# Third-attention probabilities normalised before their transposes, and head weights loaded by feature chunk, in a two-layer graph kernel on 8 cores

## The edit

In the second layer's attention each half of the exponentials (4 heads of a graph) is multiplied by its reciprocal sums on VectorE, in place, and TensorE transposes the result. The spreading of the reciprocals, their two transposes a graph, their copy and the multiplication at the output go; ScalarE copies the output out of PSUM instead. The head weights are loaded in three chunks of 344, 344 and 336 columns, the chunks of the feature products, and VectorE makes the low part of the first one. The adjacency and the constants are loaded by the queue of SyncE behind these and the first x parts, no longer by ScalarE's. Ten products of ones are left of 17. The order of the steps and the banks of the tiles are new in all tables.

```diff
...
         ("spread_a", (0, 1, 2, 3)),
-        ("features0", (4, 5, 11, 12, 13, 33, 37, 40)),
-        ("features1", (6, 7, 18, 19, 20, 21, 23, 65)),
-        ("features2", (8, 9, 10, 17, 30, 31, 32, 67)),
-        ("broadcast_r3", (135, 139, 149, 158, 163, 173, 180, 188)),
+        ("features0", (4, 7, 11, 12, 13, 19, 20, 56)),
+        ("features1", (5, 6, 8, 9, 10, 31, 52, 89)),
+        ("features2", (14, 15, 17, 21, 22, 23, 24, 58)),
...
-        ("spread_r3", (157, 162, 170, 178, 182, 191, 195, 200)),
-        ("rb_out", (163, 165, 173, 185, 186, 192, 201, 202)),
+        ("at_out", (163, 170, 175, 182, 184, 190, 192, 193)),
...
+        ("w_low0", (2,)),
-        ("max3a", (124, 141, 166, 179, 193, 203, 215, 226)),
-        ("max3b", (125, 142, 168, 180, 194, 204, 216, 228)),
-        ("recip3", (138, 151, 175, 190, 201, 210, 225, 234)),
-        ("at_norm", (160, 167, 189, 208, 209, 227, 238, 240)),
+        ("max3a", (91, 140, 153, 168, 186, 197, 212, 221)),
+        ("max3b", (92, 143, 154, 169, 187, 199, 214, 222)),
+        ("norm3a", (96, 146, 158, 174, 191, 203, 217, 225)),
+        ("norm3b", (101, 151, 163, 190, 195, 210, 223, 227)),
...
 FILL = {
-    ("spread_a", 0): 9,
-    ("features0", 0): 4,
-    ("features0", 1): 2,
-    ("features2", 0): 2,
+    ("spread_a", 0): 8,
+    ("features0", 0): 2,
 }
 
...
-        w_in = em_all[:, 0:2, :].rearrange("p i (h t o) -> p (i h) t o", h=GH // 2, t=KT)
+        w_in = em_all[:, 0:KT, :]
+        chunk = [slice(c * CW, min((c + 1) * CW, HF)) for c in range(CH)]
...
             load_x(0)
-            for h in range(GH):
-                sp.dma_start(w_in[:, h, :, :], w_heads[h]).then_inc(s_win[h], 16)
-                if h == 1:
+            for c, part in enumerate((w_chunk0, w_chunk1, w_chunk2)):
+                sp.dma_start(w_in[:, :, chunk[c]], part).then_inc(s_win[c], 16)
+                if c == 0:
                     load_x(1)
             load_x(2)
+            sp.dma_start(adj_i[:, :], adj).then_inc(s_adj, 16)
+            sp.dma_start(const[:, :], consts).then_inc(s_const_in, 16)
             load_x(3)
             sp.dma_start(wout[:, :, 0:F], w_out).then_inc(s_wout, 16)
...
-                heads = -(-min((c + 1) * CW, HF) // F)
-                pe.wait_ge(s_xhi, g + 1)
                 if g == 0:
-                    pe.wait_ge(s_whi, heads)
+                    pe.wait_ge(s_xhi, 1)
+                    pe.wait_ge(s_whi, c + 1)
                     if c == CH - 1:
                         pe.wait_ge(s_fold, 1)
+                else:
+                    pe.wait_ge(s_xsplit, g + 1)
                 dst = take(f"wh{c}", g)
                 cols = slice(c * CW, (c + 1) * CW)
                 hi, lo = xt_hi[g % R_XT], xt_lo[g % R_XT]
                 for k in range(KT):
                     mm(dst[:, 0:CW], hi[:, k, :], w_hi[:, k, cols], start=(k == 0), stop=False)
-                pe.wait_ge(s_xsplit, g + 1)
+                if g == 0:
+                    pe.wait_ge(s_xsplit, 1)
                 for k in range(KT):
                     mm(dst[:, 0:CW], lo[:, k, :], w_hi[:, k, cols], start=False, stop=False)
                 if g == 0:
-                    pe.wait_ge(s_wlo, heads)
+                    pe.wait_ge(s_wlo[c], 1)
                 for k in range(KT):
                     last = mm(dst[:, 0:CW], hi[:, k, :], w_lo[:, k, cols], start=False, stop=(k == KT - 1))
                 last.then_inc(s_whmm[c], 1)
...
             def transpose_p3(g, half):
-                pe.wait_ge(s_nb3, 2 * g + half + 1)
-                for r in (2 * half, 2 * half + 1):
-                    pe.wait_ge(*read_out(f"sc{r}", g))
+                pe.wait_ge(s_p3, 2 * g + half + 1)
                 dst = take(f"p3t{half}", g)
                 for c in range(4):
                     last = transpose(dst[:, c * N:(c + 1) * N], e3[g % R_E3][:, 4 * half + c, :], ident)
                 last.then_inc(s_p3tmm, 1)
-
-            def broadcast_r3(g):
-                pe.wait_ge(s_r3wide, g + 1)
-                dst = take("rb", g)
-                for t in range(KT):
-                    last = transpose(dst[:, t * N:(t + 1) * N],
-                                     r3_wide[g % R_AT][:, 4 * t:4 * t + 4, :].rearrange("p h d -> p (h d)"), ident)
-                last.then_inc(s_rbmm, 1)
...
-            def spread_r3(g):
-                act.wait_ge(s_r3, g + 1)
-                wait(act, s_rbmm, g - R_AT + 1)
-                activation(r3_wide[g % R_AT][:, :, :], per_head(r3[g][:, :], D), ACT.Copy).then_inc(s_r3wide, 1)
-
-            def rb_out(g):
-                act.wait_ge(s_rbmm, g + 1)
-                if g >= R_AT:
-                    act.wait_ge(*read_out("at", g - R_AT))
-                activation(rb[g % R_AT][:, :, :], split_tile("rb", g, KT), ACT.Copy).then_inc(bank_of("rb", g), 1)
+            def at_out(g):
+                act.wait_ge(s_atmm, g + 1)
+                wait(act, s_y3mm, g - R_AT + 1)
+                activation(at[g % R_AT][:, :, :], split_tile("at", g, KT), ACT.Copy).then_inc(bank_of("at", g), 1)
 
             act.dma_start(raw_a[:, :], a_heads).then_inc(s_a, 16)
...
+            def w_low0(_):
+                dve.wait_ge(s_whi, 1)
+                V.tensor_tensor(w_lo[:, :, chunk[0]], w_in[:, :, chunk[0]], w_hi[:, :, chunk[0]].bitcast(fp32),
+                                ALU.subtract).then_inc(s_wlo[0], 1)
...
-            def recip3(g):
-
-                for r in range(4):
+            def norm3(g, half):
+
+                part = slice(4 * half, 4 * half + 4)
+                for r in (2 * half, 2 * half + 1):
                     dve.wait_ge(*read_out(f"sc{r}", g))
-                V.reciprocal(r3[g][:, :], sum3[g][:, :]).then_inc(s_r3, 1)
+                V.reciprocal(r3[g][:, part], sum3[g][:, part]).then_inc(s_r3, 1)
+                dve.wait_ge(s_r3, 2 * g + half + 1)
+                V.tensor_tensor(e3[g % R_E3][:, part, :], e3[g % R_E3][:, part, :], per_head(r3[g][:, part]),
+                                ALU.mult).then_inc(s_p3, 1)
 
             def p3t_out1(g):
                 dve.wait_ge(s_p3tmm, 2 * g + 2)
                 wait(dve, s_atmm, g - R_P3T + 1)
                 V.tensor_copy(p3t[g % R_P3T][:, 4:8, :], split_tile("p3t1", g, 4)).then_inc(bank_of("p3t1", g), 1)
 
-            def at_norm(g):
-                dve.wait_ge(s_atmm, g + 1)
-                dve.wait_ge(*read_out("rb", g))
-                wait(dve, s_y3mm, g - R_AT + 1)
-                V.tensor_tensor(at[g % R_AT][:, :, :], split_tile("at", g, KT), rb[g % R_AT][:, :, :],
-                                ALU.mult).then_inc(bank_of("at", g), 1)
-
             def y3_add(g):
 
                 b = g % R_Y3
...
-            def w_heads_lo(h):
-                pool.wait_ge(s_whi, h + 1)
-                P.tensor_tensor(w_lo[:, :, h * F:(h + 1) * F], w_in[:, h, :, :],
-                                w_hi[:, :, h * F:(h + 1) * F].bitcast(fp32), ALU.subtract).then_inc(s_wlo, 1)
+            def w_low(c):
+                pool.wait_ge(s_whi, c + 1)
+                P.tensor_tensor(w_lo[:, :, chunk[c]], w_in[:, :, chunk[c]], w_hi[:, :, chunk[c]].bitcast(fp32),
+                                ALU.subtract).then_inc(s_wlo[c], 1)
```

More of the change, by code:

```diff
@@ L12 @@
         ("spread_a", (0, 1, 2, 3)),
[7 rows of a table removed]
-        ("features_out_a", (42, 45, 48, 70, 81, 87, 88, 106)),
-        ("features_out_b", (43, 46, 53, 71, 83, 91, 94, 108)),
[3 rows of a table removed]
[L25 to L30, removed]
[6 rows of a table removed]
-        ("out_projection", (153, 154, 157, 171, 174, 183, 190, 191)),
[7 rows of a table added]
@@ new lines @@
+        ("features_out_a", (34, 36, 49, 68, 81, 84, 106, 111)),
+        ("features_out_b", (35, 37, 50, 69, 82, 85, 108, 112)),
[3 rows of a table added]
+        ("transpose_gat", (60, 63, 70, 94, 102, 107, 121, 129)),
+        ("ffn_up", (66, 100, 109, 133)),
+        ("ffn_down", (72, 77, 104, 105, 116, 120, 136, 137)),
+        ("transpose_x1", (83, 87, 114, 115, 130, 135, 151, 152)),
+        ("queries", (92, 119, 140, 156)),
+        ("keys", (98, 123, 142, 159)),
[5 rows of a table added]
+        ("out_projection", (143, 153, 158, 168, 169, 178, 182, 183)),
@@ L38 @@
     ],
     "scalar": [
-        ("x_hi", (0, 3, 9, 10, 13, 14, 16, 30)),
-        ("w_heads_hi", (1, 2, 5, 6)),
[10 rows of a table removed]
-        ("wo_out", (61, 62, 73, 100, 113, 120, 124, 138)),
[3 rows of a table removed]
[L56 to L62, removed]
[4 rows of a table removed]
@@ L67 @@
-        ("rb_out", (163, 165, 173, 185, 186, 192, 201, 202)),
+        ("x_hi", (0, 2, 5, 6, 10, 19, 21, 24)),
+        ("w_heads_hi", (1, 3, 4)),
[5 rows of a table added]
+        ("attn_hi", (27, 29, 31)),
[5 rows of a table added]
+        ("wo_out", (51, 53, 71, 95, 111, 113, 138, 144)),
[3 rows of a table added]
+        ("exp_gat", (75, 79, 92, 120, 131, 134, 147, 153)),
+        ("gt_out", (84, 86, 96, 129, 133, 137, 151, 156)),
```

(101 more changed lines are left out.)

## The computation

```python
# layer 0: for the 4 heads, then once more for one head on their output
Wh = einsum('bnf,hfo->bhno', x, W)
e = leaky(f1[:, :, :, None] + f2[:, :, None, :])      # f1, f2: Wh times the halves of a
attn = softmax(where(adj > 0, e, -1e9), axis=-1)
h = elu(einsum('bhnm,bhmo->bhno', attn, Wh))
...
x = layernorm(x + layernorm(ffn(out) + out) * gamma + beta)
# layer 1
q, k, v = (split_heads(x @ w.T + b) for w, b in ...)  # 8 heads of 32
scores = where(adj == 0, -inf, einsum('bhqd,bhkd->bhqk', q, k) / sqrt(32))
attn = softmax(scores, axis=-1)
out = einsum('bhqk,bhkd->bhqd', attn, v)
x = layernorm(x + out @ Wo.T + bo)
```

## Baseline

| | before |
|---|---|
| median of 3 runs | 172.27 us (172.04 to 173.03) |
| the profiled execution | 171.6 us |
| its span on the slowest core | 170.0 us (169.1 to 170.0 over the cores) |
| TensorE busy | 158.7 us, 93% |
| TensorE weight loads | 134.7 us, 79% |
| VectorE busy | 109.4 us, 64% |
| ScalarE busy | 119.3 us, 70% |
| GpSimd busy | 40.3 us, 24% |
| chain that ended last | PE 75%, DVE 9%, issue 8%, ACT 3%, POOL 2% |

### Profiler output for the unedited kernel

How to read it: one execution, slowest core, us unless ns; L and a number is a source line. 1 busy time by engine, 2 the same in 40 slices (tenths; PEclk the granted TensorE clock), 3 DMA queues, 4 the chain that set the end, 5 groups by cost and what they waited for, 6 DMA issues and landing times.

```text
span 170.0 us, 4554 instructions; the slowest of 8 cores (169.1 to 170.0 us)
## 1 busy us (share of the span) xinstructions
PE 158.7 (93%) x1177; PEld 134.7 (79%) x1177; DVE 109.4 (64%) x336; ACT 119.3 (70%) x417; POOL 40.3 (24%) x59
## 2 busy tenths in 40 slices
PE   5998999999999999999999899999899999998770
PEld 2577999999888889898888789798779778786640
DVE  1697249952576246339804973797998895779673
ACT  3344688999999999686525936577929959948700
POOL 0335000000000250622230774444422121011002
PEclk9999999999999999999999999999999999999997
DMA  3999997000000000000000000000000002000101
GB/s 110 245 308 251 301 190 224 0 4 0 2 0 4 2 0 6 0 0 0 4 0 0 4 0 6 0 0 0 6 0 6 0 2 96 0 6 31 37 31 62
DMA packets 4888, 8.22 MB, mean 48 GB/s; under 512 B 448, under 2 KB 3072, under 8 KB 4736
## 3 DMA queue, kind: packets, MB, share of 16 engines
q1 hardware_dynamic: 4496, 7.73, 16.0%
q10 hardware_dynamic: 368, 0.20, 0.7%
HBM read 6.89 MB, written 1.05 MB: 47 GB/s over the span
## 4 chain that ended last, share of the span: by engine, by line
PE 75%; DVE 9%; issue 8%; ACT 3%; POOL 2%; ACTq 1%; DVEq 1%; POOLq 0%
PE psum L506 17%; PE psum L494 8%; PE psum L449 4%; PE psum L442 4%; PE psum L445 4%; PE psum L643 3%; PE psum L615 3%; PE psum L543 3%; PE psum L552 2%; PE psum L635 2%; PE psum L474 2%; PE psum L482 2%; PE psum L571 2%; PE psum L527 2%; PE psum L573 2%
## 5 line engine op out<-in xcount | busy, mean ns | idle before, releaser
L506 PE MATMUL psum<-wout,em_all 128*128 128x258 f32 x128 | 30.0, 382 | 0.5 <-DVE em_all L941 0.5
L506 PEld LDWEIGHTS psum<-wout,em_all 128*128 128x128 f32 x128 | 23.5, 190 | 3.8 <-issue 0.7
L1116 POOL TENSOR_TENSOR rstd<-ve,neg_half 128x1 f32<-128x1 f32 x24 | 14.1, 591 | 51.7 <-DVE ve L972 51.6
L808 ACT ACTIVATE e_all<-psum,nb 128x128 f32<-128x128 f32 x64 | 22.7, 385 | 4.2 <-DVE nb L1024 4.2
L494 PE MATMUL psum<-p1t,wh 128*128 128x128 f32 x128 | 15.7, 276 | 0.1
L494 PEld LDWEIGHTS psum<-p1t,wh 128*128 128x128 f32 x128 | 15.0, 192 | 0.8 <-issue 0.6
L684 ACT ACTIVATE wh<-psum 128x344 f32<-128x344 f32 x24 | 10.5, 468 | 6.3 <-PE psum L449 6.3
L941 DVE SCALAR_TENSOR_TENSOR em_all<-em_all,psum 128x512 f32<-128x512 f32 x16 | 10.6, 682 | 6.3 <-ACT em_all L723 6.2
L808 ACT ACTIVATION_READ_ACCUMULATOR e_all<-psum,nb 128x1 f32 x64 | 14.4, 225 | 0.0
L442 PE MATMUL psum<-w_hi,xt_hi 128*128 128x344 f32 x48 | 13.3, 358 | 0.0
L701 ACT ACTIVATE e<-e,nm 128x128 f32<-128x128 f32 x32 | 12.6, 437 | 0.0
(11 more groups left out here) (130 smaller groups left out, 402.4 us busy)
## 6 DMA issues: line engine op xcount, KB each, us to landing
em_all<-w_heads SPq DMA_DIRECT2D x4, 256.0 KB, 5.9
wout<-w_out SPq DMA_DIRECT2D x1, 1024.0 KB, 10.9
xn<-x SPq DMA_DIRECT2D x1, 1024.0 KB, 18.2
out<-fin SPq DMA_DIRECT2D x8, 128.0 KB, 1.7
ffn_w<-w_ffn SPq DMA_DIRECT2D x1, 768.0 KB, 12.5
xt<-x_t SPq DMA_DIRECT2D x1, 512.0 KB, 7.6
gt<-w_attn SPq DMA_DIRECT2D x2, 256.0 KB, 11.7
row<-rows SPq DMA_DIRECT2D x1, 384.0 KB, 15.7
```

Source lines behind the costliest of these rows:

```text
L506: last = mm(dst, em[g % R_EM][:, t, :], wout[:, t, :], start=(t == 0), stop=(t == HT - 1))
L808: last = activation(e3[g % R_E3][:, i, :], tile(f"sc{r}", g)[:, t * N:(t + 1) * N], ACT.Exp, bias=nb3[g][:, i:i + 1], accum_out=sum3[g][:, ...
L1116: P.tensor_tensor(rstd[i][g][:, :], ve[i][g][:, :], neg_half[:, :], ALU.pow).then_inc(s_rstd[i], 1)
```

## Expected

The prediction took TensorE to bound nearly the whole kernel. Its terms, -2.0 - 0.8 - 1.7 + 0.9 + 0.9, summed to -2.7 us, so 169.6 us, with a range of 167.0 to 173.0 us.

## On the chip

Slower: a run takes 2.3% more time than it did.

| | before | after |
|---|---|---|
| median of 6 runs each | 172.38 us | 190.59 us (176.15 to 191.40) |
| ratio, after over before | | 1.0234 (1.0185 to 1.0283), so about 176.4 us |
| the profiled execution | 171.6 us | 176.15 us |
| its span on the slowest core | 170.0 us | 174.4 us |
| TensorE busy | 158.7 us | 157.3 us |

In four of the six runs two to six of the cores ran at a granted clock near 0.84; the ratio leaves these runs out and rests on the other two, of 176.15 and 176.84 us. The changed kernel is slower by 2.3%, some 4.0 us (3.2 to 4.9 by the interval).

The account below looks back on a forecast made before the run.

Parts of the forecast that it names:

- The start gains 1.7 us: Kernel start: first product waits for one weight chunk, the low part comes earlier, seven fill products go; 1.7 us saved.
- Transposes and their waits, 2.8 us saved: Second layer, TensorE: 16 transposes of spread reciprocals removed, counted 2 us, and TensorE's waits for them, 0.8 us.
- VectorE and the tail, 1.8 us lost: Second layer: about 9 us more VectorE work, mostly fitting, charged 0.9 us; last graph's multiplication ahead of its transpose, 0.9 us.
- VectorE becomes the limit of the second layer: Second layer: added VectorE work and later tail cost 5.5 us against 4.5 gained, 173.3 us; slower by over 0.5%: 0.19.

## Looking back

### Why the prediction was wrong

The prediction forecast 2.7 us off and a range of 167.0 to 173.0 us; the kernel became 4.0 us slower, at about 176.4 us.

**The main cause, GpSimd's work beside VectorE's in the first layer, was not in the sum at all.** The step that failed is that the sum put the new order of the steps that the change does not touch at nothing; it cost 4 us. The new order moved the splitting of the three attention weights, ScalarE's rounding and GpSimd's subtraction, from 58 to 70 us up to 30 to 37 us. There GpSimd runs beside VectorE while VectorE multiplies the first graph's probabilities and folds the output weights. Five instructions of VectorE took 4.2 us longer than alone, the second graph's probabilities came late, TensorE on the slowest core stood idle for 0.76 and 2.99 us, and after the second pause ran at the low clock (0.78 us for a pair of 344-column products, 0.48 us at the full one). With only GpSimd's part held back until 43.8 us the kernel took 1.0001 of the time before (0.9964 to 1.0037); with ScalarE's part moved back too, 0.9993 (0.9962 to 1.0023). Either gives back the whole 4 us. The prediction read the start and the second layer and took the rest of the first layer as unchanged, though every table was new. What could have given the move away was ScalarE's table, where the three roundings went from places 75, 81 and 99 to 27, 29 and 31. GpSimd's own table had its subtractions right behind those of the head weights in both kernels; they came early because the roundings that they wait for did.

The rows show which instructions suffer. A multiplication with both inputs in SBUF went from 0.69 to 1.76 us and a fold with both inputs in SBUF from 0.42 to 1.49 us while GpSimd worked; the fold of the head weights, with one input in PSUM, took 0.42 us while GpSimd was at work on the low part of the head weights from 10.77 us. VectorE's slow instructions end about 0.3 to 0.6 us after GpSimd's (GpSimd to 32.17, 33.86, 34.72 and 36.14 us; VectorE to 32.72, 34.14, 35.01 and 36.42 us), as if each waited for the other's end. By the Trainium skill's page "SBUF — State Buffer", section "Who interferes with whom", a VectorE instruction with two SBUF inputs contends with a GpSimd instruction that reads SBUF, and one with at most one SBUF input, outside the two-port modes, does not; the trace agrees on both counts.

**"The start gains 1.7 us", from the chunked weights and fewer products of ones.** Wrong in sign. The first feature product did come earlier, at 8.40 against 9.31 us. But the premise, that four products of ones held the first product back, was read from one core: before, these took 1.89 us on the slowest core, but 1.04 us on the other seven, where the first product then still waited 0.25 to 0.77 us for weights. In the changed kernel TensorE then waited on its slowest core for the second chunk's high part (0.83 us) and low part (0.94 us), and the granted clock of 12 to 16 us fell to 0.64. By 30 us it had done 6 feature products more than the kernel before (at 0.16 us each, 0.96 us), and 12 transposes of 128 columns (0.11 us each) and two mask products (0.21 us each) less, 1.74 us: it was some 0.8 us behind, by this estimate. With nine more products of ones put in ahead of these waits, the clock of 12 to 20 us was 1.00 on all cores and the kernel took 1.4 us less. Even then hardly a lead was left: with the same start and the weights' splitting late as well, TensorE had done 12 feature products more by 30 us (1.92 us) and the same 1.74 us of other products less, a lead of 0.2 us. The products of ones taken away were not a cost to be saved. They filled waits and held the clock. By the Trainium skill's page "TensorE: Matmul & The Clock Gate", section "What's actually happening", a clock gate sets TensorE's rate by how busy TensorE has been recently. The trace agrees, with the granted clock at 0.64 behind these waits and at 1.00 where products of ones filled them.

**"Transposes and their waits, 2.8 us saved" and "VectorE and the tail, 1.8 us lost".** Together these come near what was measured, but neither is confirmed by itself. With the weights' splitting late and nine more products of ones at the start, the kernel took 0.9944 of the time before (0.9924 to 0.9964), 1.0 us less. The sum of those terms with 0.2 us for the start in place of 1.7 is -2.8 - 0.2 + 1.8 = -1.2 us. That this lies so close is partly luck, as the sum leaves out what the new order still cost in that kernel: from 30 to 60 us TensorE was busy for 28.6 of 30 us, against 30.0 before, a cost of up to 1.4 us. The cost on VectorE has a measured price: with the multiplication cut to one head of four, which takes 6.8 us of VectorE's work away, the time fell by 1.6 us in that kernel and by 1.7 us in the changed one, so about a quarter of the added work reaches the end. The 2.8 us saved were not run by themselves. What the difference leaves for them also holds everything else that the new order changed, so their size stays open.

**"VectorE becomes the limit of the second layer", the strongest way to the other side.** The direction came true and the mechanism did not make it. VectorE was 19.16 of 20 us busy from 130 to 150 us, against 14.77 before, but TensorE was also 19.66 of 20 us busy there, and taking 6.8 us of VectorE's work away gave back 1.7 us, not 5.5. The same VectorE load (19.21 of 20 us) stood in the kernel that took 1.0 us less than the one before.

**The range.** It was built around errors of the terms in the sum. Nothing in it paid for a new order of the stages that the change doesn't touch.

### What to carry to other kernels

When a change comes with new tables of order, compare for every engine where the unchanged steps have moved, and above all those that release GpSimd's work, before pricing the steps that changed: here a set of weights split 27 to 35 us earlier than before cost more than all that the change could save. Put GpSimd's work where VectorE has slack or reads PSUM, and never beside VectorE work that stands ahead of TensorE's next operand. Filler products at the start are priced by the granted clock of the stretch behind them, not by their own time.

### What the runs showed of the hardware

The clock fell behind short pauses. On the slowest core of the changed kernel three pauses of 0.84, 0.83 and 0.94 us within five microseconds were followed by a granted clock of 0.64 (a mixture of 1.2 and 2.4 GHz over 12 to 16 us), and one pause of 2.99 us by pairs of products at 0.78 us. Of the eight cores some kept 1.00 in the first place and some did not, for the same program: 1.00, 0.79, 1.00, 1.00, 0.61, 0.80, 0.79 and 1.00 from 12 to 20 us. Their waits differed too: core 7, which kept 1.00, waited 0.32 and 0.93 us for the second chunk's two parts, and core 4, at 0.61, waited 1.87 and 0.93 us.

GpSimd pays in the contention too, if less: its subtraction over 128x512 took 1.72 and 1.45 us beside VectorE, and 1.27 us in the kernel before, while VectorE's fold went from 0.42 to 1.49 us.
